# A decoder layer on one core: DVE takes over small steps of the first batch and the causal mask of two batches

## The chip, the cores and the metric

The kernel runs on one core of a Trainium2 chip. TensorE (PE in the profile) multiplies matrices and writes to the PSUM banks; VectorE (DVE) and ScalarE (ACT) read those banks; GpSimd (POOL) works on SBUF alone; SyncE (SP) only issues transfers. Each engine carries out its own list of instructions in the order in which it is written, and they wait for one another by semaphores. The metric is the device time of one execution in microseconds (us), the median of three runs.

## The reference, cut to what matters

Four sequences (batches) of 256 tokens, 256 wide, go through one decoder layer: causal self-attention with rotary positions, cross-attention to a context of 256 tokens, and a mixture of 8 experts of which 2 are taken for a token, beside a shared expert.

```python
x = x + rms(softmax(where(causal, rope(q) @ rope(k).T / 4, -inf)) @ v @ w_proj)      # 16 heads of 16, 4 key heads, q k v from layernorm(x)
x = x + softmax(rmsnorm(q2) @ rmsnorm(k2).T / 4) @ v2 @ o_w + o_b                    # 16 heads, keys from ctx
x = x + shared_expert(layernorm(x)) + sum(top-2 gate_e * expert_e(layernorm(x)))      # silu(gate) * up, then down
```

A float32 product is made of three products of a high and a low part ("_h", "_l" in the names), and a score of an attention head of bfloat16 parts stacked in the contracted dimension.

## The kernel before, in words

The work of one batch b is cut into named steps, and PLAN (line 42 on) lists, for each of the five engines, the steps in the order in which it carries them out; `x_m3.1` is head 3 of the cross-attention maxima of batch 1. Four batches are in flight at staggered stages, so the order in PLAN sets everything that happens around the change. BANKS says which of seven PSUM banks each step of TensorE writes (the eighth, Y, gathers the down projections), and a step that takes a bank waits until the last reader has emptied it.

The steps that the change and the prediction speak of:

- `self_m` (TensorE line 1122 on, DVE line 896 on): the scores of a self-attention head, rows by query, so that the maximum of a row can be taken before the exponential. TensorE first writes the causal mask into the two diagonal blocks with a product of the identity and the mask (line 1133), then adds the scores (lines 1134 and 1135). Only the blocks that are not wholly masked are made: 128 columns for the first 128 queries, 256 for the others. DVE takes the maxima of the three 128 wide blocks with one reduction (line 904), and after eight heads joins two of them (line 911).
- `self_neg` on POOL cuts eight heads' maxima into three bfloat16 parts, `self_nm` turns them on TensorE, DVE copies them out (line 917), and SP places them with a transfer as more rows of the queries (QT<-mT). Then `self_s` makes the scores again, less their maxima and with the mask, ACT takes the exponential (line 654), and `self_v` multiplies by the values. `x_m`, `x_nm`, `x_s` and `x_v` are the same for cross-attention.
- `qkv`, `q_hi`, `q_rest`, `q_mid`, `q_low` and the same for `k`: queries and keys are rotated (DVE, then a sum on POOL, line 724), cut into three bfloat16 parts (rest and low on POOL, lines 508 and 516), and turned on TensorE or by a transfer.
- `W0` to `W19`: the pieces of the weights in the order of the list `pieces` (line 450 on): a transfer to a staging buffer, the high part on ACT, the low part on POOL (line 719).
- `F`, `Fa`, `Fb`, `cb`, `M`, `A`, `D`: the 14 chunks of 128 hidden units of the experts. F: gate and up (PE line 1063). ACT: tanh. Fa, Fb: line 1027 and 1032 on DVE. M: the weight of the expert for the token (POOL line 765; chunks 11 to 13 are the shared expert and have none). A: high part on ACT (line 690) and low part on POOL (line 759). D: down into Y (line 1281). CHUNKS says in which order the 14 come: 13, 11, 12, then 0 to 10.
- `y_out` adds Y to x (DVE line 1036) and `store` writes 256 KB of a batch to memory.
- `warm` (line 1285): products that nobody reads, in places where TensorE waits for others; WARM gives their numbers, 78 in all.
- `r0` to `r14` are the router's small steps on DVE.

The lines that matter most, the DVE part of `self_m`:

```python
V.tensor_reduce(mx[:, :, h], ps[:, 0:3 * P].rearrange("p (b k) -> p b k", k=P), AX.X, ALU.max)
```

Of the kernel before, what the change touches and what calls it, by code (L numbers as in the profile page):

```python
# [32 lines left out]
WIDE = 72  # L33
VW = 32
# [9 lines left out]
        warm0.0 ln0_T.0 warm1.0 qkv0.0 qkv1.0 warm2.0 self_T0.0 self_Tk.0 self_T1.0 self_T2.0 self_T3.0 self_m0.0 self_m1.0 self_m2.0 self_m3.0  # L44
        self_m4.0 ln0_T.1 self_m5.0 self_m6.0 self_m7.0 self_m8.0 self_m9.0 self_m10.0 self_m11.0 ctx_k.0 self_m12.0 self_nm0.0 self_m13.0 self_m14.0
        qkv0.1 self_m15.0 qkv1.1 ctx_v.0 self_s0.0 self_nm1.0 self_s1.0 self_s2.0 self_s3.0 self_s4.0 self_s5.0 self_s6.0 self_s7.0 self_v0.0
        self_s8.0 self_s9.0 self_s10.0 self_s11.0 self_s12.0 self_s13.0 self_v1.0 self_s14.0 self_T0.1 self_s15.0 self_Tk.1 self_v2.0 self_T1.1
        self_m0.1 self_m1.1 self_m2.1 self_m3.1 self_v3.0 self_m4.1 self_m5.1 self_m6.1 self_m7.1 ln0_T.2 self_m8.1 self_o0.0 self_o1.0 self_m9.1
        self_m10.1 self_m11.1 self_y.0 qkv0.2 qkv1.2 self_m12.1 self_m13.1 self_m14.1 self_m15.1 self_proj.0 ctx_k.1 self_nm0.1 warm3.0 self_s0.1
        self_s1.1 self_s2.1 self_nm1.1 self_s3.1 self_s4.1 self_s5.1 self_s6.1 self_s7.1 ln1_T.0 self_v0.1 self_s8.1 self_s9.1 xq.0 self_s10.1  # L50
        self_v1.1 self_s11.1 self_s12.1 self_s13.1 self_s14.1 self_s15.1 self_Tk.2 self_v2.1 warm4.0 x_T0.0 x_T1.0 self_v3.1 x_m0.0 x_m1.0 x_m2.0
        x_m3.0 x_m4.0 x_m5.0 x_m6.0 self_o0.1 self_o1.1 x_m7.0 x_m8.0 x_m9.0 x_m10.0 x_m11.0 x_m12.0 x_nm0.0 x_m13.0 x_m14.0 x_m15.0 warm5.0 x_s0.0
        x_s1.0 x_s2.0 x_s3.0 self_T0.2 self_y.1 x_s4.0 x_s5.0 x_s6.0 x_s7.0 x_v0.0 x_nm1.0 self_proj.1 self_T1.2 x_v1.0 self_m0.2 x_s8.0 x_s9.0
        x_s10.0 x_s11.0 x_s12.0 x_s13.0 x_s14.0 x_s15.0 self_m1.2 x_v2.0 self_m2.2 self_m3.2 self_m4.2 self_m5.2 self_m6.2 self_m7.2 x_v3.0 self_m8.2
        self_m9.2 ctx_v.1 self_nm0.2 x_o0.0 x_o1.0 ln0_T.3 self_m10.2 self_m11.2 self_m12.2 self_m13.2 x_y.0 ctx_k.2 qkv0.3 qkv1.3 self_m14.2
        self_m15.2 self_s0.2 self_s1.2 self_s2.2 self_s3.2 x_proj.0 self_s4.2 ln1_T.1 self_s5.2 self_nm1.2 self_s6.2 self_v0.2 self_s7.2 xq.1
        self_v1.2 self_s8.2 self_s9.2 self_s10.2 self_s11.2 ln2_T.0 self_s12.2 self_s13.2 self_s14.2 self_s15.2 self_Tk.3 self_v2.2 F0.0 F1.0 x_T0.1
        x_T1.1 F2.0 x_m0.1 x_m1.1 x_m2.1 x_m3.1 x_m4.1 gl.0 D0.0 D1.0 x_m5.1 x_m6.1 F3.0 x_m7.1 x_m8.1 x_m9.1 x_m10.1 self_v3.2 x_m11.1 x_m12.1
        x_nm0.1 self_o0.2 D2.0 x_m13.1 self_o1.2 x_m14.1 x_m15.1 x_s0.1 x_s1.1 x_s2.1 x_s3.1 self_T0.3 x_s4.1 x_s5.1 x_nm1.1 self_y.2 x_v0.1 self_m0.3
# [1304 lines left out]
```

## Time and profile before

| what | us |
|---|---|
| three runs, median (lowest to highest) | 338.74 (338.31 to 339.48) |
| the profiled execution | 339.31 |
| its span, from the first to the last instruction | 336.6 |
| PE busy, of 2945 matmuls | 317.5 |
| DVE busy | 241.8 |
| ACT busy | 193.2 |
| POOL busy | 187.2 |

The rows stem from one profiled execution; what an engine is said to be busy is the time covered by its instructions. Consecutive instructions of one engine overlap a little, so that the distance between two starts is less than a duration, above all on PE, where a row of 0.28 us is followed by the next after 0.11 to 0.12 us.

### The profile page before, as it was taken

How to read it: one execution, taken by the hardware profiler on the slowest of the kernel's cores; microseconds unless marked ns; L12 is line 12 of the kernel's file. 1: busy time of each engine (PE TensorE's matmuls, PEld its weight loads, DVE VectorE, ACT ScalarE, POOL GpSimd, SP SyncE). 2: the span in 40 equal slices, each digit the busy share in tenths (PEclk: the TensorE clock that was granted, in tenths of full speed). 3: DMA queues.
4: the chain of work that ended last, by engine and by line, in shares of the span. 5: the costliest groups of instructions: out<-in, count | busy, mean ns of one | idle time of the engine just before them, and what ended most of it. 6: DMA issues, size and time to landing. Idle time of an engine off the chain costs nothing.

```text
span 336.6 us, 8098 instructions
## 1 busy us (share of the span) xinstructions
PE 317.5 (94%) x2945; PEld 264.0 (78%) x2946; DVE 241.8 (72%) x645; ACT 193.2 (57%) x434; POOL 187.2 (56%) x328
## 2 busy tenths in 40 slices
PE   6999789897999999899999999999999999999993
PEld 2578557564567788577988999789998889999993
DVE  5489499569949979995977899845996737455431
...
PEclk9999999999899999999999999999999999999999
...
DMA packets 40587, 19.99 MB, mean 59 GB/s; under 512 B 33004, under 2 KB 38860, under 8 KB 40548
## 3 DMA queue, kind: packets, MB, share of 16 engines
...
q14 instruction: 16, 0.13, 0.1%
...
## 4 chain that ended last, share of the span: by engine, by line
PE 66%; DVE 16%; POOL 8%; issue 5%; ACT 3%; DMA 2%; POOLq 0%; DVEq 0%; ACTq 0%
PE bank L1063 27%; PE bank L1281 10%; PE bank L1205 7%; DVE mx L904 5%; PE bank L1145 3%; DVE mx L906 3%; PE bank L1086 2%; PE bank L1120 2%; PE bank L1182 2%; PE bank L1183 2%; DVE xn L829 2%; PE bank L1176 2%; PE bank L1268 2%; PE bank L1292 1%; PE bank L1178 1%
## 5 line engine op out<-in xcount | busy, mean ns | idle before, releaser
L654 ACT ACTIVATE prob<-bank 128x384 f32<-128x384 f32 (+1 forms) x128 | 62.0, 552 | 20.1 <-PE bank L1183 9.8
L759 POOL TENSOR_TENSOR act_l<-stage,act_h 128x256 fp32r<-128x256 f32 (+1 forms) x56 | 41.1, 738 | 36.1 <-ACT act_h L690 36.1
L765 POOL TENSOR_TENSOR stage<-stage 128x256 f32<-128x256 f32 x44 | 32.5, 739 | 25.4 <-DVE stage L1032 19.6
L1027 DVE SCALAR_TENSOR_TENSOR stage<-stage,bank 128x256 f32<-128x256 f32 (+1 forms) x56 | 23.2, 416 | 30.0 <-ACT stage L676 29.5
L906 DVE TENSOR_REDUCE mx<-bank 128x2 f32<-128x512 f32 x64 | 40.7, 679 | 1.2 <-PE bank L1145 1.2
L690 ACT CAST act_h<-stage 128x256 fp32r<-128x256 f32 (+1 forms) x56 | 22.6, 407 | 28.0 <-POOL stage L765 13.3
L676 ACT ACTIVATE stage<-bank 128x256 f32<-128x256 f32 (+1 forms) x56 | 21.5, 387 | 28.8 <-PE bank L1063 14.5
L1281 PE MATMUL bank<-wd_h,act_h 128*128 128x256 f32 (+1 forms) x112 | 33.9, 303 | 1.8 <-POOL act_l L759 1.8
L904 DVE TENSOR_REDUCE mx<-bank 128x3 f32<-128x384 f32 x64 | 31.9, 550 | 4.6 <-PE bank L1135 4.5
L1063 PE MATMUL bank<-fT_h,wg_h 128*128 128x256 f32 (+1 forms) x112 | 33.9, 303 | 0.2 <-DVE mx L906 0.2
L1281 PE MATMUL bank<-wd_l,act_h 128*128 128x256 f32 (+1 forms) x112 | 31.6, 282 | 0.0
L1281 PE MATMUL bank<-wd_h,act_l 128*128 128x256 f32 (+1 forms) x112 | 31.5, 282 | 0.0
L1063 PE MATMUL bank<-fT_l,wg_h 128*128 128x256 f32 (+1 forms) x112 | 31.4, 280 | 0.0
L1063 PE MATMUL bank<-fT_h,wg_l 128*128 128x256 f32 (+1 forms) x112 | 31.4, 280 | 0.0
L1063 PE MATMUL bank<-fT_h,wu_l 128*128 128x256 f32 (+1 forms) x112 | 31.3, 280 | 0.0
L1063 PE MATMUL bank<-fT_h,wu_h 128*128 128x256 f32 (+1 forms) x112 | 31.3, 279 | 0.0
L1063 PE MATMUL bank<-fT_l,wu_h 128*128 128x256 f32 (+1 forms) x112 | 31.2, 279 | 0.0
L1281 PEld LDWEIGHTS bank<-wd_h,act_h 128*128 128x128 f32 (+1 forms) x112 | 21.1, 189 | 3.6 <-ACT act_h L690 2.5
L1032 DVE SCALAR_TENSOR_TENSOR stage<-stage,bank 128x256 f32<-128x256 f32 (+1 forms) x56 | 23.0, 414 | 1.1
L500 DVE COPY oT<-bank 128x256 f32<-128x256 f32 x32 | 13.4, 419 | 13.4 <-PE bank L1205 12.9
L1063 PEld LDWEIGHTS bank<-fT_h,wg_h 128*128 128x128 f32 (+1 forms) x112 | 20.9, 187 | 1.3 <-issue 0.6
L1145 PE MATMUL bank<-KT_x,QT 96*128 96x256 bf16 x128 | 20.3, 280 | 1.3 <-DVE mx L906 1.0
...
## 6 DMA issues: line engine op xcount, KB each, us to landing
...
```

Source lines behind the costliest of these rows:

```text
L654: A.activation(prob[:, prob_turn[kind + "_s", b, h], 0:width], banks[kind + "_s", b, h][:, 0:width], ACT.Exp, scale=HD ** -0.5)\
L690: A.copy(act_p[0][0:r, m % 2], act[0:r, m % 2]).then_inc(ah_ready.sem, 1)
L759: L.tensor_tensor(act_p[1][0:r, m % 2], act[0:r, m % 2], act_p[0][0:r, m % 2], ALU.subtract).then_inc(al_ready.sem, 1)
L765: L.tensor_tensor(act[:, n % 2], act[:, n % 2], cb[:, c // 2 % 2, c % 2 * S:(c % 2 + 1) * S], ALU.mult).then_inc(fc_ready.sem, 1)
L904: ins = V.tensor_reduce(mx[:, :, h], ps[:, 0:3 * P].rearrange("p (b k) -> p b k", k=P), AX.X, ALU.max)
L906: ins = V.tensor_reduce(mx[:, 0:TT, h], two(ps[:]), AX.X, ALU.max)
L1027: V.scalar_tensor_tensor(part, part, 1.0, g, ALU.add, ALU.mult).then_inc(fa_ready.sem, 1)
L1032: V.scalar_tensor_tensor(part, part, 0.5, u, ALU.mult, ALU.mult).then_inc(fb_ready.sem, 1)
L1063: ins = e.matmul(out, lhs[i][:, c, lcols], rhs[j][:, c, rcols], start=n == 0, stop=n == len(todo) - 1, skip_group_check=True)
L1145: ins = e.matmul(banks["x_m", b, h][:, t * S:(t + 1) * S], QT[0:SW, h, tile(t)], KT_x[0:SW, h, :], start=True, stop=True, skip_group_check ...
L1205: ins = e.matmul(o, v, p, start=kt == 0, stop=kt == TT - 1, skip_group_check=True, tile_position=(0, VW * j))
L1281: ins = e.matmul(two(Y[:])[:, t], act_p[ai][0:r, m % 2, tile(t)], wd[wi][0:r, c, :], start=m == 0 and t == 0 and i == 0, stop=m == NCH - 1 ...
```

## The change

1. The first batch's `W0` low part, the sum of the rotation (`rot0.0`, `rot1.0`), `q_rest` and `q_low` go from POOL to DVE. So do, at the other end, the low parts `A12.3` and `A13.3` of the last two chunks of batch 3.
2. In batches 2 and 3 (b >= SCANNED) TensorE writes no mask in `self_m`. DVE runs over the bank backward with two `tensor_tensor_scan`s, which keep a running maximum and add the mask's value to it at each step, and write back into the bank; the value at the first column of a block row is the maximum, and a copy takes two of them per head. The join of line 911 falls away there.
3. CHUNKS ends with the shared chunk 12 instead of 10, so that the last chunk needs no M. `y_out` and `store` are cut into two halves of 128 tokens.
4. The first batch's context is loaded early into the buffer oT instead of rot2. The pieces k_img_w and v_img_w come before w_proj and q_w. `masks` is loaded first.
5. PLAN, BANKS and WARM are new: WARM has 84 products. Small buffers are packed into one; the topf buffer lies on gt.

```diff
+SCANNED = 2
...
-CHUNKS = [NCH - 1] + list(range(NEC, NCH - 1)) + list(range(NEC))
+CHUNKS = [NCH - 1] + list(range(NEC, NCH - 2)) + list(range(NEC)) + [NCH - 2]
...
-WARM = (12, 8, 23, 12, 15, 8,)
+WARM = (12, 7, 21, 2, 9, 6, 14, 10, 3,)
...
-        W_QKV, W_PROJ, W_Q, W_K, W_V, W_O = range(1, 7)
+        W_QKV, W_K, W_V, W_PROJ, W_Q, W_O = range(1, 7)
...
+                if (kind, b, g) == ("self", 0, 0):
+                    e.wait_ge(*cl_ready(b, 1))
                 copy(oT[:, g], banks[kind + "_v", b, g][:, 0:S]).then_inc(oT_ready[kind].sem, 1)
...
             def store(b):
-                sp.wait_ge(*x3_ready(b, 1))
-                sp.dma_start(out_v[b], x[:, b]).then_inc(out_done.sem, 16)
+                for t in range(TT):
+                    sp.wait_ge(*x3_ready(b, t + 1))
+                    sp.dma_start(out_v[b][:, t], x[:, b, t]).then_inc(out_done.sem, 16)
...
-                    if kind == "self":
+                    if kind == "self" and b < SCANNED:
                         ins = V.tensor_reduce(mx[:, :, h], ps[:, 0:3 * P].rearrange("p (b k) -> p b k", k=P), AX.X, ALU.max)
+                    elif kind == "self":
+
+                        if (b, h) == (SCANNED, 0):
+                            e.wait_ge(masks_loaded, 32)
+                        for c0, c1 in ((0, P), (P, 3 * P)):
+                            part = ps[:, c0:c1][:, ::-1]
+                            ins = V.tensor_tensor_scan(part, part, mask_row[:, S + c0 - c1:][:, ::-1], MASKED, ALU.max, ALU.add)
+                        ins.then_inc(head_scan.sem, 1)
+                        e.wait_ge(*head_scan(b - SCANNED, h + 1))
+                        ins = V.tensor_copy(mx[:, 0:TT, h], ps[:, 0:2 * P].rearrange("p (t k) -> p t k", k=P)[:, :, 0])
...
             def ffn_add(b):
                 e.wait_ge(*down_done(b, NCH))
-                V.tensor_tensor(x[:, b], two(Y[:]), x[:, b], ALU.add).then_inc(x3_ready.sem, 1)
+                for t in range(TT):
+                    V.tensor_tensor(x[:, b, t], two(Y[:])[:, t], x[:, b, t], ALU.add).then_inc(x3_ready.sem, 1)
...
-                e.matmul(diagonal(ps), identb[:], mask_q[:].unsqueeze(1).to_broadcast([P, 2, P]), start=True, stop=False, skip_group_check=True)
-                e.matmul(ps[:, 0:P], QT[0:SW, h, 0:P], KT_s[0:SW, h // GQ, 0:P], start=False, stop=False, skip_group_check=True)
-                e.matmul(ps[:, P:3 * P], QT[0:SW, h, P:S], KT_s[0:SW, h // GQ, :], start=False, stop=True, skip_group_check=True)\
+                masked = b < SCANNED
+                if masked:
+                    e.matmul(diagonal(ps), identb[:], mask_q.unsqueeze(1).to_broadcast([P, 2, P]), start=True, stop=False, skip_group_check=True)
+                e.matmul(ps[:, 0:P], QT[0:SW, h, 0:P], KT_s[0:SW, h // GQ, 0:P], start=not masked, stop=not masked, skip_group_check=True)
+                e.matmul(ps[:, P:3 * P], QT[0:SW, h, P:S], KT_s[0:SW, h // GQ, :], start=not masked, stop=True, skip_group_check=True)\
```

Of the new PLAN, these stretches matter. In batch 1, `self_nm0.1` now stands on DVE behind `self_m10.1` instead of behind `self_m15.1`. In batch 2, DVE:

```
 x_nm1.0 self_y.1 x_v0.0 self_m0.2 self_m1.2 self_m2.2 self_m3.2 x_v1.0 self_m4.2 x_v2.0 self_m5.2 ln0n.3 self_m6.2 self_m7.2 x_v3.0 self_m8.2
 ln0_T.3 x_d0.0 self_m9.2 x_o0.0 self_m10.2 self_nm0.2 self_m11.2 x_d1.0 x_o1.0 self_m12.2 self_m13.2 ctx_v.1 self_m14.2 x_y.0 self_m15.2 qkv0.3
 qkv1.3 self_nm1.2 self_proj.1 self_add.1 x_proj.0 self_v0.2 ln1s.1 ln2s.0 ln1n.1 self_v1.2 ln2n.0 ln1_T.1 self_v2.2 self_Tk.3 ln2_T.0 xq.1
 self_v3.2 lg.0 xq_norm.1 self_d0.2 self_d1.2 self_o0.2 self_o1.2 Fa0.0
```

And in batch 3, TensorE:

```
 self_m0.3 D2.0 self_m1.3 self_m2.3 cb1.0 F5.0 x_v3.1 cb2.0 F6.0 x_o0.1 self_m3.3 self_m4.3 self_m5.3 cb3.0 D3.0 x_o1.1 cb4.0 cb5.0 D4.0 F7.0
 D5.0 self_m6.3 F8.0 x_y.1 self_m7.3 self_m8.3 D6.0 ctx_v.2 x_proj.1 ln1_T.2 self_nm0.3 D7.0 self_m9.3 ctx_k.3 self_m10.3 F9.0 self_m11.3 F10.0
 D8.0 self_m12.3 self_m13.3 F11.0 self_s0.3 F12.0 xq.2 self_m14.3 self_m15.3
```

## Rows read from the trace of the kernel before

**Rows 1.** The page, part 1: busy time of each engine.

```profile
PE 317.5 (94%) x2945; PEld 264.0 (78%) x2946; DVE 241.8 (72%) x645; ACT 193.2 (57%) x434; POOL 187.2 (56%) x328
```

**Rows 2.** The page, part 4: the chain that ended last, by engine and by line.

```profile
PE 66%; DVE 16%; POOL 8%; issue 5%; ACT 3%; DMA 2%; POOLq 0%; DVEq 0%; ACTq 0%
...
PE bank L1063 27%; PE bank L1281 10%; PE bank L1205 7%; DVE mx L904 5%; PE bank L1145 3%; DVE mx L906 3%; PE bank L1086 2%; PE bank L1120 2%; PE bank L1182 2%; PE bank L1183 2%; DVE xn L829 2%; PE bank L1176 2%; PE bank L1268 2%; PE bank L1292 1%; PE bank L1178 1%
```

**Rows 3.** Busy time by stretch: window, its length, busy of PE, weight load, DVE, ACT, POOL.

```profile
40.00:60.00 20.00, 17.84 (x160) 12.97 (x158) 18.95 (x47) 11.33 (x22) 16.96 (x24) 1.00 0.70 179
...
92.70:127.80 35.10, 33.68 (x352) 26.77 (x350) 27.83 (x75) 25.34 (x58) 18.77 (x36) 1.00 0.25 62
...
127.80:206.10 78.30, 76.77 (x759) 65.64 (x758) 66.23 (x170) 48.13 (x110) 37.80 (x71) 1.00 0.21 36
...
252.00:333.20 81.20, 79.41 (x700) 74.47 (x698) 41.55 (x134) 39.05 (x96) 43.87 (x65) 1.00 0.02 8
```

**Rows 4.** Timeline of DVE: the stretch of batch 2's maxima: start, duration, instruction, idle before.

```profile
99.48 2.88 DVE L904 TENSOR_REDUCE mx<-bank 128x3 f32<-128x384 f32 x6
...
127.78 0.74 DVE L1027 SCALAR_TENSOR_TENSOR stage<-stage,bank 96x256 f32<-96x256 f32 x2
```

**Rows 5.** Groups of instructions on DVE and PE: count, busy, mean ns, idle before.

```profile
L904 DVE TENSOR_REDUCE mx<-bank 128x3 f32<-128x384 f32 x64 | 31.9, 550 | 4.6 <-PE bank L1135 4.5
...
L906 DVE TENSOR_REDUCE mx<-bank 128x2 f32<-128x512 f32 x64 | 40.7, 679 | 1.2 <-PE bank L1145 1.2
...
L876 DVE SCALAR_TENSOR_TENSOR kr<-kr,rrms,rows 128x256 f32<-128x256 f32 x8 | 5.9, 783 | 0.3 <-POOL rrms L753 0.2
...
L1032 DVE SCALAR_TENSOR_TENSOR stage<-stage,bank 128x256 f32<-128x256 f32 x52 | 21.5, 416 | 1.1
...
L856 DVE COPY V_s<-bank 128x64 f32<-128x64 f32 x8 | 1.7, 213 | 0.0
...
L508 DVE TENSOR_TENSOR kr<-kr,stack 128x256 f32<-128x256 f32 x8 | 3.9, 493 | 1.4 <-ACT stack L626 1.4
```

**Rows 6.** Timeline of TensorE: a mask and its scores, batch 0's first F, a step of values.

```profile
20.39 0.27 PE L1133 MATMUL bank<-mask_q,identb 128*128 128x256 bf16 x1
...
20.51 0.22 PE L1134 MATMUL bank<-KT_s,QT 96*128 96x128 bf16 x1
...
124.50 0.36 PE L1063 MATMUL bank<-fT_h,wg_h 128*104 128x256 f32 x1
...
136.41 0.84 PE L1205 MATMUL bank<-prob,V_s 128*17 128x256 f32 x16
```

**Rows 7.** Timeline of POOL: first batch's small steps.

```profile
12.19 2.11 POOL L724 TENSOR_TENSOR rot<-rot 128x320 f32<-128x320 f32 x2 [0.44 <-DVE rot L853]
...
17.40 0.56 POOL L516 TENSOR_TENSOR stack_k<-rot,stack_k 128x64 bf16<-128x64 f32 x2
```

**Rows 8.** The chain of waits, 28 to 62 us: start, duration, what.

```profile
30.81 1.38 POOL wo_l L719 x2
...
53.99 1.41 DVE mx L904 x3
...
58.57 2.46 DMA QT<-mT
```

**Rows 9.** The page, part 2: granted clock; and the stretch in which it fell.

```profile
PEclk9999999999899999999999999999999999999999
...
84.00:86.00 2.00, 2.00 (x9) 0.95 (x8) 2.00 (x5) 0.85 (x2) 2.00 (x4) 0.50 0.03 8
```

**Rows 10.** Timeline of the last chunks, all engines.

```profile
328.21 0.74 POOL L765 TENSOR_TENSOR stage<-stage 128x256 f32<-128x256 f32 x1
...
329.22 0.42 DVE L1032 SCALAR_TENSOR_TENSOR stage<-stage,bank 128x256 f32<-128x256 f32 x1
...
331.40 0.72 POOL L759 TENSOR_TENSOR act_l<-stage,act_h 128x256 fp32r<-128x256 f32 x1 [0.52 <-ACT act_h L690]
...
332.26 0.36 PE L1281 MATMUL bank<-wd_h,act_h 128*128 128x256 f32 x1 [0.99 <-POOL act_l L759]
```

More of the change, by code:

```diff
@@ L43 @@
     "tensor": """
[L44 to L59, printed above, removed]
@@ new lines @@
+        warm0.0 ln0_T.0 warm1.0 qkv0.0 qkv1.0 warm2.0 self_T0.0 self_T1.0 self_Tk.0 self_T2.0 self_T3.0 self_m0.0 self_m1.0 self_m2.0 self_m3.0
+        self_m4.0 self_m5.0 self_m6.0 ln0_T.1 ctx_k.0 self_m7.0 self_m8.0 self_m9.0 self_m10.0 self_m11.0 qkv0.1 self_m12.0 self_m13.0 self_nm0.0
+        qkv1.1 self_m14.0 self_m15.0 ctx_v.0 self_s0.0 self_s1.0 self_nm1.0 self_s2.0 self_s3.0 self_s4.0 self_s5.0 self_s6.0 self_v0.0 self_s7.0
+        self_s8.0 self_s9.0 self_s10.0 self_s11.0 self_s12.0 self_v1.0 self_s13.0 self_s14.0 self_s15.0 self_Tk.1 self_v2.0 warm3.0 self_T0.1
@@ new lines @@
+        self_T1.1 self_v3.0 self_m0.1 self_m1.1 self_m2.1 self_m3.1 ln0_T.2 self_o0.0 self_o1.0 self_m4.1 self_m5.1 self_y.0 qkv0.2 qkv1.2 self_m6.1
+        self_m7.1 self_m8.1 self_m9.1 self_m10.1 self_proj.0 ctx_k.1 self_nm0.1 self_m11.1 self_m12.1 self_m13.1 self_m14.1 self_m15.1 warm4.0
+        self_s0.1 self_s1.1 self_s2.1 self_s3.1 self_s4.1 self_s5.1 self_s6.1 self_s7.1 self_v0.1 ln1_T.0 self_nm1.1 warm5.0 xq.0 self_s8.1 self_s9.1
+        self_s10.1 self_s11.1 self_v1.1 self_s12.1 self_s13.1 self_s14.1 self_s15.1 self_Tk.2 self_v2.1 warm6.0 x_T0.0 x_T1.0 self_v3.1 x_m0.0 x_m1.0
@@ new lines @@
+        self_T1.3 x_v0.1 cpt.0 x_s8.1 x_s9.1 x_s10.1 cb0.0 F3.0 x_v1.1 x_s11.1 F4.0 x_s12.1 x_s13.1 x_s14.1 x_s15.1 x_v2.1 self_m0.3 D2.0 self_m1.3
+        self_m2.3 cb1.0 F5.0 x_v3.1 cb2.0 F6.0 x_o0.1 self_m3.3 self_m4.3 self_m5.3 cb3.0 D3.0 x_o1.1 cb4.0 cb5.0 D4.0 F7.0 D5.0 self_m6.3 F8.0 x_y.1
+        self_m7.3 self_m8.3 D6.0 ctx_v.2 x_proj.1 ln1_T.2 self_nm0.3 D7.0 self_m9.3 ctx_k.3 self_m10.3 F9.0 self_m11.3 F10.0 D8.0 self_m12.3
+        self_m13.3 F11.0 self_s0.3 F12.0 xq.2 self_m14.3 self_m15.3 self_s1.3 D9.0 D10.0 self_s2.3 self_s3.3 self_s4.3 self_s5.3 self_s6.3 self_s7.3
@@ L694, in router_exp @@
                 A.activation(gt[:, 1], gt[:, 0], ACT.Exp).then_inc(gate_exp.sem, 1)
+            e.wait_ge(warm_ready, 1)
+            A.copy(small[:, 7:8], prob[:, 0, 0:1])
             program("scalar", {
```

266 lines of the change are left out of this document (142 added, 124 removed).

## The prediction, made before the result was known

> **What bounds the kernel now.** I read the busy times first: PE 317.5 of 336.6 us, DVE 72%, ACT and POOL 57% and 56% [rows 1]. The chain of waits puts 66% on PE, but 16% on DVE and 8% on POOL [rows 2]. The table by stretch tells where: in 40 to 60 us DVE is busy 18.95 of 20, between 92.7 and 127.8 us 27.83 of 35.1, while from 127.8 us on PE leaves out 1.5 us in 78.3 and after 252 us 1.8 in 81.2 [rows 3]. So there are two parts. Until F0.0 at 124.5 us [rows 6] the end is set by DVE, by POOL's queue and by transfers; each us won or lost there moves all that follows. Behind it the products come without a pause, and the end moves by what PE has to do, as long as nobody keeps it waiting. The last 4 us are a chain of POOL steps [rows 10]. All sums are made against the span of 336.6 of the profiled execution, which took 339.31; the median of the runs is 0.57 lower, 338.74, and I carry differences over to it.
>
> **Head, minus 0.3.** POOL works on batch 0's sums, rests and low parts from 12.19 to 17.96 us without a break [rows 7]. Now q's go to DVE: two sums (POOL 2.11 for both), two rests, two low parts, at 0.49 each for a 128x256 form there [rows 5], beside k's on POOL. The chain then runs through ACT's casts, which stay, so of the 2 us or so that POOL loses only some 0.3 shows. Bounds: minus 1.0 (no cast in between) and plus 0.7 (DVE's ln0s.1 now stands ahead of qkv0.0 and waits for the second x_load). W0's low part on DVE, two instructions of 128x384 (estimate 0.6 each from the 0.49), lies in DVE's wait for ACT's cast of xT. The first batch's context goes to oT; the wait that guards it stands ahead of DVE's copy of self_v0.0, behind sixteen maxima, and the low part is now POOL's second step, so it costs nothing; without that cover DVE's queue, the maxima of batch 1 first, would wait. On SP the three x_loads pass W1, which is W_K's piece and not needed before batch 0's maxima are under way. The memset and the packed buffers: nothing.
>
> **Batches 0 and 1, minus 3.1.** (a) In the chain, POOL's W5 (wo_l, 1.38 us at 30.81) stands between the maxima and the rotated sum [rows 8]. It moves behind qkv0.1, qkv1.1 and k_rest0.1: minus 1.4. (b) From 53.99 the chain is batch 1's last maxima on DVE, then self_nm0.1, and the transfer QT<-mT of 2.46 us [rows 8]. Now the copy stands ahead of five maxima of 0.47 each, 2.35 us, so the transfer starts earlier and the maxima cover it. In front of self_s0.1 there now stand those maxima's scores and nine warm products, so I take 1.7 of 2.35. What is then late is ACT: sixteen exponentials in a row. Bounds of (a) and (b) together: 0 and minus 4.5. WARM has six products more, 1.3 us at 0.21 each; they lie in waits, and that is their price if the cover goes. The clock was 0.5 in 84 to 86 us (1.2 of 2.4 GHz), where PE did warm products in a wait for the maxima, and 1.00 otherwise [rows 9]; I count no change.
>
> **What a scan costs.** No row shows a DVE instruction that steps backward, writes to a bank, or needs the last element's result. Reductions of 384 and 512 elements take 550 and 679 ns: 1.01 ns per element and 0.16 fixed [rows 5]. Six in a row take 2.88 us [rows 4], so one follows another after 0.47, that is 0.08 fixed. From below: two scans of 128 and 256 elements at that pace take 0.55, and the copy, which waits until the second has ended, 0.2 (the 64 element copy takes 0.21 whole [rows 5]): 0.75 per head, 0.28 above the 0.47 of today. From above: the slowest form, 783 ns for 256 elements with two tensors read [rows 5], is 2.4 ns per element: 0.93 + 0.16 + 0.2 = 1.3, 0.83 above today. I take 2 ns per element, 0.77 + 0.16 + 0.2 = 1.13, or 0.66 more per head: nearer to the upper end, because the chained element, the second input and the write of 384 results can each only add. (The form of rows 5 with two inputs and 256 results takes 416 ns; a scan like it is the lower end.)
>
> The Trainium skill, "DVE: opcode table, instruction layouts, handler registers and perf-mode slots", section "Datapath and trigger behaviour", says that the built-in tensor_tensor_scan passes its result back to an earlier stage and runs at half throughput. No row before shows it; by the paced reduction of rows 5 half throughput would be 2.0 ns per element, and with the full pace instead the whole sum below would be the cheap scan's of the rivals.
>
> **Batch 2, plus 4.4.** On DVE, from x_v0.0 at about 92.7 to Fa0.0 at 127.78 [rows 4], 27.83 of 35.1 us are busy [rows 3]. Sixteen heads add 10.6. Moved in ahead of Fa0.0: the copy of self_v3.2, two reciprocals and two self_o, 1.3; moved out: xq_rest, xq_low and ctx_k.2, 2.0. Net 9.9. Of the 7.3 us idle I let 5.5 be used, as the scans m0 to m3 now stand in the waits for x_v1.0: 4.4 us stick out. Bounds with the scan's: minus 1.7 (0.28 for each head) and plus 9 (0.83, and 2 us less of the idle time used). The 16 masks saved on PE are worth nothing here, as DVE is late.
>
> **Behind F0.0, minus 2.6.** A mask takes 0.12 of PE, from the start at 20.39 to that at 20.51 [rows 6]; batch 3's sixteen make 1.8 to 1.9. self_v3.2 (at 136.41, 0.84 [rows 6], 0.77 to the next) now comes ahead of F0.0, so PE has 2.6 us less left. CHUNKS and the two halves of y_out change no number of products.
>
> **Batch 3, plus 1.0.** Between self_m0.3 and self_m15.3 the new PE list holds eight F (12 products of 0.117, 1.4 each), seven D (0.7), four projections of 12 products (ctx_v.2, x_proj.1, ctx_k.3, xq.2: 5.6), the scores at 0.17 and small ones: 24.5 us by my count. DVE's has 16 heads at 1.13 (18.1), eight pairs Fa, Fb (5.6) and a dozen others: 33.2. DVE is 8.7 longer. PE can be ahead by its seven banks, 4 to 5 us of DVE's work, and 4.2 show. Against that, some 3.2 of the PE pauses of today in 127.8 to 206.1 and around lie where the new list has work. Bounds: minus 1 and plus 8.7.
>
> **The end, minus 1.4.** Today the last M but one begins at 328.21, and one more M and ACT's and POOL's steps bring the last low part at 331.40 and the last D at 332.26 [rows 10]. The new last chunk has no M, and its low part is DVE's: DVE is free after Fb13 at 329.22 + 0.42 [rows 10], does A12 and A13 at 0.49 each [rows 5], to about 330.7; D12 (0.7) ends at 330.9, D13 starts there. minus 1.4; bounds minus 1.8 and minus 0.5. Two halves of y_out cost a fixed 0.08 more, and the second, smaller transfer lands no later: 0.
>
> **Sum.** minus 0.3, 3.1, plus 4.4, minus 2.6, plus 1.0, minus 1.4 = minus 2.0: span 334.6, median 338.74 - 2.0 = 336.7.
>
> **Rivals.**
> DVE becomes the bound in batch 3 (slower). The place is PE's waits for banks between F5.0 and F12.0. For it: DVE has 33.2 us to do there against PE's 24.5, and F's banks are emptied by the same queue as the scans. Against: seven banks of lead. It decides once less than about 5 us of the 8.7 are absorbed; with none absorbed or given back the term is 8.7 instead of 1.0: minus 2.0 + 7.7 = 344.4.
> Cheap scan (faster). At 0.75 per head batch 2 adds 4.5 - 0.7 - 5.5 = minus 1.7, and batch 3's excess, 26.8 against 24.5, is absorbed and the pauses are given back, minus 0.9 for 1.0: minus 2.0 - 6.1 - 1.9 = minus 10.0, 328.7. For it: every two-input form but one runs at 1 ns per element. Against: the chained element.
> The front gains don't come: ACT's exponentials in batch 1 end as late as now, and the casts set the head. Then minus 2.0 + 3.4 = plus 1.4, 340.1. For it: ACT is on both paths. Against: the chain of rows 8 names POOL and the transfer, not ACT.
>
> **How the numbers follow.** Forecast 0.45, DVE-bound 0.25, cheap scan 0.17, no front gain 0.13. About 0.3% (1.0 us) is what a measurement tells from no change. The forecast's own spread (scan 1.0 to 1.25 per head, 331 to 341) gives 0.35 of its 0.45 to faster, 0.06 to same and 0.04 to slower; cheap scan is faster; DVE-bound is slower but for 0.02; no front gain splits 0.03, 0.05, 0.05. Faster 0.55, same 0.13, slower 0.32. The range of 329 to 344.5 holds the forecast and most of both outer cases.
>
> **What would show it.** The scans' mean: 0.34 + 0.60 us of pace or so at 2 ns per element (0.42 and 0.68 whole), 0.29 and 0.42 if cheap. Fa0.0 at 127.8 - 0.3 - 3.1 + 4.4 = 128.8. self_nm0.1's transfer ahead of the last maxima of batch 1. The idle time of PE's F and self_m steps that ends with DVE's scan or Fb: 4 us or so in batch 3, 9 if DVE is the bound. The last D 2.6 us behind the start of the last M, where today it is 332.26 - 328.21 = 4.05 behind the last but one, which is the same chunk's turn. The forecast is wrong if Fa0.0 comes after 131 or before 126, or if PE's waits behind it exceed 6 us.

## The result, and the profile after

The changed kernel takes 351.81 us (median of 4 runs, 350.99 to 352.85); the kernel before took 339.11 on the same chip (338.31 to 340.96). The ratio is 1.0368, with a 95% interval of 1.0315 to 1.0421: slower by 12.7 us, where 2.0 us faster was forecast and the range ended at 344.5. The profiled execution has a span of 348.9 us against 336.6, a difference of 12.3, so the trace shows nearly all of it.

First the page of the changed kernel, its lines that answer to [rows 1], [rows 2] and [rows 9], and the group of the scans:

```profile
span 348.9 us, 8189 instructions
PE 324.1 (93%) x2920; PEld 263.2 (75%) x2920; DVE 262.8 (75%) x720; ACT 194.3 (56%) x435; POOL 184.4 (53%) x318
PEclk9999999998998999859999999999999999999999
PE 49%; DVE 29%; POOL 10%; ACT 6%; issue 4%; DMA 1%; DVEq 0%; POOLq 0%; ACTq 0%
...
L935 DVE TENSOR_TENSOR_SCAN bank<-bank,mask_row 128x128 f32<-128x128 f32 x64 | 32.0, 546 | 2.2 <-PE bank L1173 2.2
```

VectorE has 21.0 us more to do [rows 1], and its share of the chain went from 16% to 29% [rows 2]. TensorE issues 25 products fewer and is yet busy 6.6 us longer: some of them ran at a lower clock. The clock row is below 9 in four slices, where before it was so in one [rows 9]; one slice, at about 153 us, reads 5.

Then the table by stretch, which answers to [rows 3]. The columns are the window, its length, the busy time of PE, weight load, DVE, ACT and POOL, the granted clock, and the DMA share with GB/s:

```profile
40.00:60.00 20.00, 17.92 (x161) 14.00 (x162) 18.18 (x47) 11.83 (x23) 18.26 (x25) 1.00 0.67 151
92.10:131.10 39.00, 34.30 (x332) 24.51 (x328) 34.81 (x98) 22.45 (x49) 17.76 (x34) 0.96 0.26 55
131.10:140.60 9.50, 9.27 (x91) 9.21 (x88) 8.24 (x27) 6.08 (x17) 2.39 (x4) 1.00 0.30 57
140.60:150.90 10.30, 6.34 (x44) 3.45 (x42) 10.12 (x21) 4.94 (x13) 5.16 (x12) 0.76 0.01 3
150.90:164.90 14.00, 14.00 (x127) 9.72 (x128) 6.19 (x26) 9.54 (x19) 4.60 (x8) 0.81 0.01 3
165.00:196.30 31.30, 30.20 (x263) 27.41 (x262) 29.24 (x86) 14.23 (x31) 18.68 (x29) 1.00 0.27 52
196.30:218.70 22.40, 21.18 (x225) 18.45 (x222) 19.62 (x60) 14.86 (x39) 9.96 (x19) 1.00 0.05 15
```

F0.0 starts at 131.1 (before: 124.5 [rows 6]), and Fa0.0 at 134.63 (before: 127.78 [rows 4]). So 6.6 of the 12.3 us are there by F0.0. The next 6.7 come between it and F0.3, and the end gives 1.0 back, 0.7 of it up to the last D. The fourth line is the conspicuous one: from x_m0.1 (140.6) to x_s0.1 (150.9) VectorE is busy 10.12 of 10.30 us and TensorE 6.34. The line below it looks full at 14.00 of 14.00 us, but at a clock of 0.81: nearly 40% of that time is at 1.2 GHz.

For later comparison, the starts of some steps on TensorE, in us from the start of the span, in the kernels that carry the argument (the last five are experiments, told below). A step's start is that of its first product; in self_m and self_s it is the first product of scores, behind the mask where there is one:

| | before | after | order_only | scan_b3 | scan_only | graft | graft2 |
|---|---|---|---|---|---|---|---|
| self_s0.1 | 61.2 | 58.0 | 57.9 | 58.6 | 62.6 | 57.6 | 57.7 |
| x_s0.0 | 87.9 | 88.0 | 87.8 | 88.0 | 89.2 | 87.4 | 87.7 |
| self_m4.2 | 99.8 | 98.9 | 98.2 | 98.9 | 100.9 | 97.9 | 98.0 |
| self_m15.2 | 111.7 | 114.7 | 110.4 | 111.1 | 121.1 | 110.1 | 112.7 |
| F0.0 | 124.5 | 131.1 | 125.8 | 127.1 | 134.7 | 125.9 | 125.5 |
| x_m0.1 | 129.8 | 140.6 | 135.3 | 136.5 | 139.9 | 136.2 | 130.8 |
| x_s0.1 | 141.6 | 150.9 | 145.6 | 146.9 | 151.8 | 147.1 | 142.0 |
| F0.3 | 296.4 | 309.7 | 303.7 | 305.4 | 316.7 | 301.3 | 296.3 |
| D13.3 | 332.3 | 344.9 | 338.9 | 340.6 | 352.5 | 337.1 | 332.0 |

A timeline of VectorE shows one head after another in batch 2, with start, duration and instruction; a line with x2 is the short and the long scan of one head:

```profile
95.87 0.16 DVE L938 COPY mx<-bank 128x2 f32<-128x2 f32 x1
95.95 1.00 DVE L935 TENSOR_TENSOR_SCAN bank<-bank,mask_row 128x128 f32<-128x128 f32 x2
96.99 0.16 DVE L938 COPY mx<-bank 128x2 f32<-128x2 f32 x1
97.06 1.00 DVE L935 TENSOR_TENSOR_SCAN bank<-bank,mask_row 128x128 f32<-128x128 f32 x2
98.10 0.16 DVE L938 COPY mx<-bank 128x2 f32<-128x2 f32 x1
```

From copy to copy it is 1.12 us, against a forecast of 1.13; the two forms (128 and 256 elements) take 420 and 672 ns, so 1.97 ns per element and 0.17 us fixed. The price of the scan was the best term of the sum.

### The profile page after: what moved, and what is told of

Same layout as the page of the kernel before. It is cut to its first block, busy times and chain, and to the rows that moved or that the text cites. A ratio compares the mean times of both kernels' runs of the same rounds, so it can differ in the third digit from the quotient of the medians.

```text
span 348.9 us, 8189 instructions
## 1 busy us (share of the span) xinstructions
PE 324.1 (93%) x2920; PEld 263.2 (75%) x2920; DVE 262.8 (75%) x720; ACT 194.3 (56%) x435; POOL 184.4 (53%) x318
## 4 chain that ended last, share of the span: by engine, by line
PE 49%; DVE 29%; POOL 10%; ACT 6%; issue 4%; DMA 1%; DVEq 0%; POOLq 0%; ACTq 0%
PE bank L1099 21%; PE bank L1319 7%; DVE bank L935 6%; DVE mx L940 5%; PE bank L1243 5%; POOL wg_l L537 3%; PE bank L1220 2%; DVE mx L928 2%; PE bank L1156 2%; PE bank L1221 2%; PE bank L1183 2%; PE bank L1330 2%; PE bank L1122 2%; DVE xn L853 1%; PE bank L1306 1%
## 5 line engine op out<-in xcount | busy, mean ns | idle before, releaser
L692 ACT ACTIVATE prob<-bank 128x384 f32<-128x384 f32 (+1 forms) x128 | 61.3, 551 | 37.6 <-PE bank L1217 17.4
L553 POOL TENSOR_TENSOR act_l<-stage,act_h 128x256 fp32r<-128x256 f32 (+1 forms) x54 | 40.9, 758 | 30.9 <-ACT act_h L728 29.2
L940 DVE TENSOR_REDUCE mx<-bank 128x2 f32<-128x512 f32 x64 | 39.3, 681 | 0.7 <-PE bank L1183 0.6
L935 DVE TENSOR_TENSOR_SCAN bank<-bank,mask_row 128x128 f32<-128x128 f32 x64 | 32.0, 546 | 2.2 <-PE bank L1173 2.2
L1099 PE MATMUL bank<-fT_h,wg_l 128*128 128x256 f32 (+1 forms) x112 | 31.4, 280 | 0.0
L1319 PE MATMUL bank<-wd_l,act_h 128*128 128x256 f32 (+1 forms) x112 | 31.3, 280 | 0.0
L1319 PE MATMUL bank<-wd_h,act_l 128*128 128x256 f32 (+1 forms) x112 | 31.3, 280 | 0.0
L1099 PE MATMUL bank<-fT_l,wg_h 128*128 128x256 f32 (+1 forms) x112 | 31.3, 279 | 0.0
```

The source lines that it names most:

```text
L553: engine.tensor_tensor(act_p[1][0:r, m % 2], act[0:r, m % 2], act_p[0][0:r, m % 2], ALU.subtract).then_inc(al_ready.sem, 1)
L692: A.activation(prob[:, prob_turn[kind + "_s", b, h], 0:width], banks[kind + "_s", b, h][:, 0:width], ACT.Exp, scale=HD ** -0.5)\
L935: ins = V.tensor_tensor_scan(part, part, mask_row[:, S + c0 - c1:][:, ::-1], MASKED, ALU.max, ALU.add)
L940: ins = V.tensor_reduce(mx[:, 0:TT, h], two(ps[:]), AX.X, ALU.max)
L1099: ins = e.matmul(out, lhs[i][:, c, lcols], rhs[j][:, c, rcols], start=n == 0, stop=n == len(todo) - 1, skip_group_check=True)
L1319: ins = e.matmul(two(Y[:])[:, t], act_p[ai][0:r, m % 2, tile(t)], wd[wi][0:r, c, :], start=m == 0 and t == 0 and i == 0, stop=m == NCH - 1 ...
```

## Experiments

Each ratio is to the kernel before, run beside the experiment; its median was 338.97 to 339.45 us in these sessions. Medians of two sessions can differ by most of 1 us without a cause in the kernel: warm_less, told below, has the span of the changed kernel (348.9) and a median 0.8 lower. So differences are given by the medians and by the spans of the traces where they disagree.

### What the scans cost, and what the order costs

**order_only**, the new lists without scans:

```
-SCANNED = 2
+SCANNED = 4
```

> The changed kernel with no scan at all: TensorE adds the mask to the scores in all four batches, as before, and VectorE reduces 384 elements per head; every list of steps, the banks, the warm products and the end stay as changed. It tells the scans from the new order. Theory S (the scans' 0.65 us per head, 20.8 us more of VectorE, are what made the kernel slower): F0.0 comes some 6 us earlier than 131.1, batch 3 gives back 4 more, the 32 masks cost 2 to 3 us of TensorE: 340 to 343. Theory O (the new order loses by itself, whatever the masks cost: POOL's weight parts ahead of self_neg1.1, batch 1's cross maxima in one run of their own with the clock at 0.50 behind them, DVE's queue): the order was made around long scans, so taking them away gives only their part of batch 2, 347 or more, and the clock stays at 0.50 for 8 us or more somewhere between 135 and 156.

It took 344.79 us, ratio 1.0154 (1.0107 to 1.0201). So the order alone costs 5.3 us, and the scans in that order 7.0 (351.81 - 344.79); by the spans of the traces (336.6, 342.9 and 348.9) it is 6.3 and 6.0. The measurement fell between the two theories: neither has it alone. The stretches of theory O were there, as its trace shows (columns as above):

```profile
125.80:135.30 9.50, 9.27 (x90) 9.18 (x87) 8.24 (x27) 6.03 (x16) 2.39 (x4) 1.00 0.29 55
135.30:145.60 10.30, 6.14 (x44) 3.45 (x41) 10.09 (x21) 4.99 (x13) 5.15 (x12) 0.82 0.02 4
145.60:160.30 14.70, 14.57 (x128) 9.98 (x129) 6.28 (x27) 9.54 (x19) 4.60 (x8) 0.78 0.01 3
```

The pause of 4 us and the low clock behind it stand here as in the changed kernel, with no scan anywhere. They belong to the order.

**scan_b3**, the scans in batch 3 alone (`SCANNED = 3`).

> The changed kernel with the scans in batch 3 alone; in batch 2 TensorE adds the mask again. It splits the scans' share by batch. Theory S: batch 2's scans are worth the 6.5 us that F0.0 lost, batch 3's about 4: 345 to 346, F0.0 at 125. If batch 3's scans are the dear ones (DVE 33 us against 24.5 of TensorE there): 349 or more. Theory O: 349 or more too, but with F0.0 after 129.

It took 346.20 us, ratio 1.0185 (1.0136 to 1.0233), 0.2 above theory S's 345 to 346, though with F0.0 at 127.1 and not at its 125. Batch 2's scans are worth 5.6 us in the changed kernel (351.81 - 346.20), or 4.4 by the spans (348.9 - 344.5). Batch 3's are worth 1.4 at most: of its 1.7 us over order_only at D13.3, 1.3 stand already at F0.0 in this pair of traces, ahead of every scan.

**scan_only**, the order of before with the scans of batches 2 and 3 (its small buffers packed as in the change, for space):

```
+                    elif kind == "self":
+                        for c0, c1 in ((0, P), (P, 3 * P)):
+                            part = ps[:, c0:c1][:, ::-1]
+                            ins = V.tensor_tensor_scan(part, part, mask_row[:, S + c0 - c1:][:, ::-1], MASKED, ALU.max, ALU.add)
...
+                masked = b < SCANNED
```

> The kernel before, in its own order, with one thing of the change: batches 2 and 3 mask and reduce by the two scans and the copy, and TensorE issues no mask for their maxima. Theory S: DVE has 10.4 us more in each of two stages whose idle time is 4.9 of 19.3 (92.7 to 112) and 7.1 of 31.2 (146.1 to 177.3), so 5.5 and 3.3 stick out, less 1.9 of masks saved where TensorE is the bound: about 346, between 344 and 350. Theory O: the scans are absorbed by the banks and the waits, 342 or less, and nearly all of the loss of the change is its order.

It took 357.5 us, ratio 1.0524 (1.0474 to 1.0573): 18 us, beyond theory S. Its stretches of batch 2's and batch 3's maxima, self_m0 to self_s0:

```profile
96.10:121.40 25.30, 18.52 (x140) 13.66 (x137) 23.36 (x63) 10.57 (x21) 10.78 (x20) 0.87 0.39 73
156.10:185.20 29.10, 22.89 (x185) 17.21 (x182) 22.60 (x73) 12.66 (x26) 8.33 (x15) 0.82 0.25 47
```

These stretches take 16.9 and 18.6 us in the kernel before (95.1 to 112.0 and 146.1 to 164.7, by the starts of the same steps), so scans for which no room was made cost 8.4 and 10.5 us, about as much as they add to VectorE (0.65 for each of 16 heads, 10.4). Idle time elsewhere in the stage absorbed little of them; that it lies at other places of VectorE's list is my reading. The clock is below 1.00 in both (0.87 and 0.82), as TensorE waits, and no run tells its share. Against this the new order is good at what it was made for: in batch 3 it hides nearly all of it.

### Where the order loses

**keep_clock** and **keep_clock2**: products that nobody reads, into the bank that the next real product overwrites.

```
+                keep(e, banks["x_m", b, h], 2 if b == 1 and h > 1 else 0)     # keep_clock2: 1
...
+                    if (kind, b, h) == ("x", 1, 0):
+                        keep(e, ps, 12)                                       # keep_clock2: 11
```

> The changed kernel with products that nobody reads put into TensorE's waits: two of 128x512 ahead of each head's x_m of batch 1 from the third on, twelve ahead of x_s0.1, all into the bank that the real product then overwrites. In the changed kernel TensorE waits for VectorE's reductions from 142 to 151 us, the clock falls to 0.50 at 146 and stays there until 156. Theory C (the clock costs: 5 us of scores and transposes at half pace): the clock stays at 1.00, self_m0.3 comes 2.2 us earlier than 164.9, and the time is 349.6. Theory N (ScalarE's exponentials and the router's steps on VectorE set x_s.1, whatever the clock): the clock stays up and the time does not move, 351.8 within 0.7.

> As keep_clock, with less filling: one product of 128x512 ahead of each head's x_m of batch 1 from the third on, eleven ahead of x_s0.1. With two and twelve x_s0.1 came 2.2 us later than without (153.1 for 150.9), and the stage behind it was 2.3 us shorter (11.7 for 14.0 us up to self_m0.3), so the filling may have paid out as much as the clock gave back. Theory C: with x_s0.1 at 150.9 and the clock at 1.00, self_m0.3 comes at 162.7 and the time is 349.6. Theory N (the stage is as long as ScalarE and VectorE make it): self_m0.3 stays at 164.9, 351.8. If one product per head is too little to hold the clock, it falls as before.

The first took 350.99 (1.0355, 1.032 to 1.039): the clock stayed up, and the time fell by 0.8 only, next to theory N's 351.8 within 0.7 and far from theory C's 349.6. But x_s0.1 came at 153.1 instead of 150.9, because the twelve products ended later than the transfer, and the stage behind it took 11.7 us instead of 14.0. The second took 350.01 (1.0331, 1.0269 to 1.0394), with x_s0.1 at 150.4. In its trace the two stretches are:

```profile
140.10:150.40 10.30, 10.29 (x69) 6.05 (x67) 10.10 (x21) 4.94 (x13) 5.15 (x12) 1.00 0.01 3
150.40:163.00 12.60, 11.56 (x128) 8.03 (x128) 6.15 (x26) 9.53 (x19) 4.61 (x8) 1.00 0.01 3
```

The same steps now take 12.6 us instead of 14.0 up to self_m0.3, and the last D comes at 342.9 for 344.9. Of the 2.0 us, 0.5 were there at F0.0 (130.6 for 131.1), so the trace gives the clock 1.5; the medians differ by 1.8, and their intervals overlap. Theory C holds, for a size of 1.5 to 1.8 us; the first run hid it, because its filling cost as much as it returned.

**graft** and **graft2** have no scans, and take the change's lists up to one place and those of before from there on; both keep the end of the change in batch 3. graft changes over behind self_v3.2 of batch 2, graft2 behind self_m7.2:

```
-CHUNKS = [NCH - 1] + list(range(NEC, NCH - 2)) + list(range(NEC)) + [NCH - 2]
+EARLY = [NCH - 1] + list(range(NEC, NCH - 1)) + list(range(NEC))
+LATE = [NCH - 1] + list(range(NEC, NCH - 2)) + list(range(NEC)) + [NCH - 2]
+def chunks(b):
+    return LATE if b == B - 1 else EARLY
```

> No scans; the steps of the change's order up to self_v3.2 of batch 2 (head, batches 0 and 1, batch 2's self attention), behind that the order of before, with its chunks in batches 0 to 2, and the end of the change in batch 3. Against the kernel order_only it changes only what stands behind F0.0. If the order's loss lies behind F0.0 (by the landmarks of order_only 6.0 of its 7.3 us at F0.3), this gives 339 to 340. If the loss is made ahead of it (the cross queries' projection xq.1 comes 7 us later in the new order, so x_m0.1 stands 9.5 us behind F0.0 instead of 5.3), 342 or more.

> As graft, but the change's order only up to self_m7.2 of batch 2; from there on the order of before, so xq.1 stands where it stood. At that place order_only was 1.5 us ahead of before (self_m4.2 at 98.2 for 99.8). If this lead is carried through and the end gives its 0.6: 337 to 337.5, faster than both. The rival: what stands behind (ScalarE's and VectorE's queues in batch 2) is no earlier for it: 338.8, as the end alone.

graft took 342.78 (1.0105, 1.0061 to 1.0150), the expectation's second case: with the order of before from F0.0 on, x_m0.1 still stands 10.3 us behind F0.0, where before it is 5.3. graft2 took 338.02 (0.9972, 0.9949 to 0.9996), 1.1 us faster than before, between its two cases, and the fastest of all. Where the 1.1 us come from is open: the end alone gave 0.6 (tail_only, below), and the lead of 1.9 us at self_m4.2 is a lag of 1.0 at self_m15.2 and at F0.0. The two differ by 4.8 us and by one stretch of the lists. First graft, then graft2, from F0.0 to x_m0.1:

```profile
125.90:136.20 10.30, 7.44 (x57) 7.15 (x54) 6.61 (x16) 6.66 (x17) 2.72 (x6) 0.75 0.28 53
```

```profile
125.50:130.80 5.30, 5.30 (x57) 5.23 (x54) 4.74 (x13) 5.18 (x14) 0.82 (x2) 1.00 0.72 70
```

The same 57 products take 10.30 us in graft and 5.30 in graft2. Of the 5.0 us between them 2.9 are waiting, and 2.1 are more busy time at a clock of 0.75 (7.44 for 5.30). The projection xq.1 of the cross queries starts at 123.5 in graft and at 118.9 in graft2 (before: 117.9, changed kernel: 128.8), and the chain from it through VectorE and ScalarE to x_T0.1 has nothing left to hide behind. The longest wait of TensorE in that stretch of graft, by who waits for whom, with the total, the times and the longest:

```profile
PE bank L1159 <- DVE stack L529: 2.9, 1, 2.9
```

That is x_T0.1, the first transpose of the cross queries, waiting for their low part. The order of the change hides that chain under F1, F2, D0 and self_proj.2 (9.27 of 9.50 us busy, third line of the table after), and for that it has only D1.0 and x_nm0.1 beside the sixteen reductions of x_m.1. As I read it, the late xq.1 is paid either way, by waits here or there.

**xq_early** and **filled** tried to take this back in the changed kernel itself. In VectorE's list:

```
-... self_m12.2 self_m13.2 ctx_v.1 self_m14.2 x_y.0 self_m15.2 qkv0.3 qkv1.3 self_nm1.2 self_proj.1 self_add.1 ... ln1s.1 ... xq.1
+... self_m12.2 self_proj.1 self_m13.2 self_add.1 ctx_v.1 ln1s.1 self_m14.2 x_y.0 self_m15.2 ln1n.1 qkv0.3 qkv1.3 self_nm1.2 ln1_T.1 x_proj.0 self_v0.2 xq.1
```

> The changed kernel, scans and all, with the cross queries of batch 1 back at their place among batch 2's scores: VectorE adds self_proj.1 and takes ln1s.1 between the last four maxima instead of behind them, TensorE does ln1_T.1 behind x_proj.0 and xq.1 behind self_s7.2; ScalarE and POOL follow. graft and graft2 differ in the order from self_m7.2 to self_v3.2, xq.1 among it, and by 5.0 us at F0.3. Theory X (the late xq.1 alone): x_m0.1 comes at 136 instead of 140.6, the time falls by 3 to 5, to 347 to 349. The rival: TensorE has F1, F2, D0 and self_proj.2 in front of x_m0.1 anyway, so the queries wait for it and x_m.1 still runs alone: x_m0.1 2 us earlier at most (xq.1's own 1.4 us), and the same waits and the clock at 0.50 behind it, 351.

> As xq_early, and in addition the work that stood between F0.0 and x_m0.1 (F2.0 in part, self_o.2, gl.0, D0.0, self_y.2, self_proj.2) stands among batch 1's cross maxima, as in the order before. Theory X2 (the loss behind F0.0 is real work done too early, so that TensorE has none while VectorE reduces): TensorE's waits between F0.0 and self_m0.3 (5.0 us) fall below 2, the clock stays at 1.00 there, self_m0.3 comes at 160 to 161 instead of 164.9, the time is 347 to 348. The rival: VectorE's queue (self_o, self_y, r0 to r5 among the sixteen reductions) is the bound of the stage in either order: 350 or more.

They took 363.67 (1.0717, 1.0673 to 1.0762) and 365.95 (1.0800, 1.0755 to 1.0845). Both theories missed. With the scans, VectorE's queue gives ln1_T.1 and xq.1 their inputs so late that, placed earlier in TensorE's and ScalarE's lists, they stop the scores behind them: xq.1 itself starts at 130.0, later than in the changed kernel, self_s8.2 at 131.6 instead of 122.9, and F0.0 at 142.9 and 142.7. From F0.0 to self_m0.3 it is 35.5 and 36.8 us against 33.8 in the changed kernel, so the filling of x_m.1 brought nothing either. That the scans push VectorE's steps behind them is a reading, for these lists did not run without scans. What is shown is that this way of moving xq.1 forward costs 12 to 14 us.

**third_shared** had the chunks of batch 0 as before, with F3.0 and D2.0 among the cross maxima (`LATE if b else EARLY`, and one step later for M and A on POOL).

> The changed kernel with the chunks of batch 0 in the order of before (its third chunk a shared one, which needs no router weights), so that F3.0 and D2.0, 2.2 us of TensorE, can stand among batch 1's cross maxima as they did before; Fa3.0 and Fb3.0 stand behind x_m12.1 on VectorE; M and A of batch 0 one step later on POOL. Theory R (moving a shared chunk to the end took real work out of the one stretch of the middle in which TensorE waits for VectorE's reductions: this is a price of the shorter end): TensorE's waits between x_m0.1 and x_s0.1 fall from 4.2 by 2.2 us, the time falls by 2 to 3, to 349.3. The rival: VectorE has 0.84 us more ahead of the router, so the gain is spent there: 351 or more.

It took 369.98 (1.0886, 1.0834 to 1.0937) and is inconclusive. The lists that it needed put M and A one step later against ScalarE's and TensorE's in batch 3's stage, which took 40.9 us from self_m0.3 to self_m15.3 for 31.4; that swallows what it was to measure.

### The front

**warm_less**, three products instead of ten ahead of x_s0.0 (`WARM[7] = 3`).

> The changed kernel with 3 instead of 10 warm products ahead of x_s0.0. In its trace these ten take 3.85 us at the clock of 0.50 and end 1.6 us after the transfer QT<-mT has landed by its length elsewhere (84.2 + 2.2). Theory W (the warm products themselves are what x_s0.0 waits for): x_s0.0 comes at 86.6 instead of 88.0 and the time falls by 1 to 1.4, unless the clock then stays at 0.50 into the scores, which would give it back. The rival: x_s0.0 waits for the transfer, 88.0 and 351.8 as now.

x_s0.0 came at 86.4 for 88.0, so there the products were what the scores waited for. Yet the time was 350.98 (1.0347, 1.0301 to 1.0393) at the same span, and self_m15.2 started at 114.9 for 114.7. The 1.6 us were gone already at x_s7.0 (90.3 for 90.1), before the first scan, and self_m0.2 came at 92.6 for 92.1. The expectation had named the reason: the clock stayed at 0.50 into the scores. First the changed kernel, then warm_less:

```profile
88.00:90.00 2.00, 2.00 (x22) 1.51 (x21) 2.00 (x6) 1.61 (x4) 1.60 (x5) 1.00 0.53 182
90.00:92.00 2.00, 2.00 (x26) 1.22 (x26) 0.98 (x3) 1.53 (x3) 0.00 (x0) 1.00 0.53 184
```

```profile
88.00:90.00 2.00, 2.00 (x15) 1.36 (x14) 2.00 (x6) 1.51 (x4) 1.45 (x5) 0.50 0.60 185
90.00:92.00 2.00, 2.00 (x19) 1.45 (x20) 0.72 (x2) 0.45 (x2) 0.00 (x0) 0.71 0.50 161
```

TensorE is busy throughout in both and gets 34 products done for 48. So the run does not tell what an earlier x_s0.0 at full clock would be worth.

**neg_first**, POOL's and SP's lists in batch 1:

```
-... W8.0 self_proj.0 W9.0 qkv0.2 qkv1.2 ln1s.0 self_neg1.1 ... W11.0 xq.0
+... W8.0 self_proj.0 qkv0.2 qkv1.2 self_neg1.1 ln1s.0 W9.0 ... xq.0 W11.0
```

> The changed kernel with only POOL's and SP's lists touched in batch 1: POOL does self_neg1.1 and ln1s.0 ahead of W9's low part, and xq.0 ahead of W11's; SP issues self_nm1.1 ahead of the load of W11. It tests why x_s0.0 comes at 88.0 as before, although self_s0.1 comes 3.2 us earlier. Theory P (POOL's queue, 1.1 us for each half of a weight part, ate the gain): self_s8.1 comes at 63 instead of 66.0, x_m0.0 at 74 instead of 76.1, x_s0.0 at 86, and the time falls by about 2, to 349.8. Theory E (ScalarE's sixteen exponentials and the casts set the pace there): self_s8.1 may move, x_m0.0 and x_s0.0 stay within 0.5 of where they are, 351.8.

It took 356.56 (1.0531, 1.0482 to 1.0580), 4.7 more. self_s8.1 came at 70.0 for 66.0, x_s0.0 at 93.4 for 88.0 and F0.0 at 136.1 for 131.1: a delay ahead of batch 2 goes through its scans nearly whole. The chain of waits of this kernel names the cause:

```profile
66.60 0.73 SPq L574
...
67.38 3.45 DMA stage<-in_wu
...
70.85 0.02 ACT wu_h L611
```

With W9's low part later, the next loads came later too (two staging buffers), and ScalarE's cast of W11, which stands ahead of the scores' exponentials in its list, waited for the load. The diagnosis was wrong as well: the last maximum of batch 1's second half starts only at 60.24 in the changed kernel and POOL takes it up at 61.33, so at most 1 us was POOL's. It is late because VectorE does self_proj.0, self_add.0 and ln1s.0 between these maxima.

### The end

**tail_only**, the kernel before with the change's last chunk, low parts and halves of the output, in batch 3 alone:

```
+def chunks(b):
+    return LATE if b == B - 1 else EARLY
...
+                "A": act_low(e, V),
```

> The kernel before with only the end of the change, in batch 3 alone: its last chunk is a shared one (no M), the last two low parts are VectorE's, and output is added and stored in two halves. If the term of the prediction holds, 339.1 - 1.4 = 337.7, and the last D comes 2.6 to 3.0 us behind the start of the last M. The rival is that VectorE or ScalarE is as late as POOL was, or that the shorter end is spent again in the store: 339.1 within 0.5.

It took 338.82 against 339.45 (0.9985, 0.9960 to 1.0009): 0.6 us, not told from zero. Both of the term's claims can be read, first in the kernel before (from F0.3 to F13.3, and from there to the last D's end), then in this one:

```profile
296.40:326.60 30.20, 30.20 (x258) 30.04 (x259) 14.98 (x53) 13.95 (x36) 18.25 (x26) 1.00 0.03 10
326.60:333.10 6.50, 4.74 (x38) 4.30 (x36) 1.68 (x4) 1.79 (x5) 3.97 (x6) 1.00 0.00 0
```

```profile
295.70:327.30 31.60, 30.93 (x257) 30.15 (x258) 15.46 (x54) 14.19 (x36) 19.04 (x27) 1.00 0.03 10
327.30:332.30 5.00, 4.61 (x38) 4.28 (x36) 2.45 (x6) 1.67 (x5) 1.72 (x3) 1.00 0.00 2
```

The end is 1.5 us shorter, as forecast. But the stretch ahead of it, of the same steps, is 1.4 longer and no longer full. A shared chunk needs no router weights, and as I read the lists the one that went to the end had covered the router's steps: F3.3 starts 2.1 us behind F2.3 before (302.6, 304.7) and 5.4 here (302.1, 307.5), behind cpt.3 and the six cb.3. No run took this alone.

## Why the prediction was wrong, by its own steps

By the landmarks, the forecast and the trace are 14.3 us apart (minus 2.0 and plus 12.3). Up to F0.0 it is 5.6 (plus 1.0 forecast, plus 6.6 came), from there to F0.3 it is 8.3 (minus 1.6 and plus 6.7), and the end is 0.4.

**Head, minus 0.3: too small.** self_m0.0 starts at 18.3 for 19.9 and self_s0.0 at 29.5 for 31.0, so 1.5 us, outside the bound of 1.0.

**Batches 0 and 1, minus 3.1: the step that failed ahead of F0.0.** self_s0.1 comes 3.2 us earlier (58.0 for 61.2), where head and this term together said 3.4. That is luck in part: 1.5 of it is the head's, so this term gave 1.7 there. Transfer self_nm0.1 is issued at 55.6, ahead of the last maxima, as the text asked. But the second half of the maxima is ready later than before (self_s8.1 at 66.0 for 65.1), x_m0.0 leads by 0.9 (76.1 for 77.0), and at x_s0.0 nothing is left (88.0 for 87.9), where ten warm products at a clock near 0.50 hold the scores. The prediction worked out a gain at self_s0.1 and carried it whole to the end; its rival "the front gains don't come" is right in what came of them. The scans have no part in this: x_s0.0 is at 87.8 in order_only too. That kernel is ahead again at self_m4.2 and self_m15.2 by 1.6 and 1.3 us, which I put down to the new place of batch 2's first maxima, and is 1.3 behind at F0.0, of which self_v3.2, moved ahead, explains 0.8.

**What a scan costs: right**, 1.12 for 1.13 us. The cheap scan is out. The Trainium skill, "DVE: opcode table, instruction layouts, handler registers and perf-mode slots", section "Datapath and trigger behaviour", says half throughput, and the trace agrees: 1.97 ns per element against 1.01 for the reduction [rows 5].

**Batch 2, plus 4.4: right in size.** The scans of this batch are worth 5.6 us by the medians and 4.4 by the spans; at F0.0 the changed kernel stands 5.3 behind order_only and 4.0 behind scan_b3. That holds 4.4 as well as it can be told. The stage from self_m0.2 to F0.0 has 39.0 us where before it had 29.4 (95.1 to 124.5), part of it work moved in. So 4.8 to 6.0 of the 10.4 us that sixteen scans add lay in idle time or in room made for them; the sum had 5.5 and 0.7 for these.

**Behind F0.0, minus 2.6: the step that failed most.** TensorE's products were counted, and the order was taken to run without a pause because the old one did [rows 3]. order_only, which issues batch 3's masks as before, needs 6.0 us more than before from F0.0 to F0.3 (177.9 for 171.9), though self_v3.2 had gone ahead. What the runs showed in its place: xq.1 projected late, x_m.1 nearly alone beside VectorE's reductions, and a clock that fell. graft and graft2 differ by 4.8 us, and their traces by 5.0 from F0.0 to x_m0.1. How much of order_only's 6.0 each of these makes, and how much the moved shared chunk, no run splits.

**Batch 3, plus 1.0: right in size, by a wrong count.** 24.5 of TensorE against 33.2 of VectorE was forecast; the trace has 30.20 and 29.24 busy of 31.3 us there. The terms that the prediction names for TensorE add up to 24.4 already, so the small steps (cb, x_v, x_o and others) were taken at next to nothing. VectorE was not the longer one by 8.7 us, and 4 us of waits were named where 1.1 came. That the scans of this batch cost 1.4 or less, near the 1.0, is luck. The rival of this place, VectorE as the bound of batch 3, is out, though its 344.4 is the nearest number: a time alone does not prove its mechanism.

**The clock: no change was counted**, and behind x_m0.1 1.5 to 1.8 us came, by keep_clock2.

**The end, minus 1.4: right at the end, wrong in the sum.** POOL's last M, VectorE's last low part and the last D in the changed kernel, to be held against [rows 10]:

```profile
342.18 0.73 POOL L789 TENSOR_TENSOR stage<-stage 128x256 f32<-128x256 f32 x1
...
344.19 0.43 DVE L553 TENSOR_TENSOR act_l<-stage,act_h 128x256 fp32r<-128x256 f32 x1 [0.24 <-ACT act_h L728]
...
344.88 0.28 PE L1319 MATMUL bank<-wd_h,act_h 128*128 128x256 f32 x1
```

The last D starts 2.7 us behind the last M (2.6 was forecast). What moving the chunk took from the router's cover was not counted; with it the end is worth 0.1 in tail_only's trace and 1.0 in that of the changed kernel.

**The tests named beforehand** gave: Fa0.0 at 134.63, after 131, so the forecast was wrong by its own mark; TensorE's idle time from F0.0 to the last D 7.5 us, over the 6 that were the limit:

```profile
131.10:344.90 213.80, 206.27 (x1883) 183.36 (x1880) 154.85 (x446) 115.64 (x271) 103.49 (x169) 0.98 0.12 25
```

By medians the order costs 5.3, the scans of batch 2 5.6 and those of batch 3 1.4, and by spans 6.3, 4.4 and 1.6. These are differences along one row of kernels and add up to the whole by construction; that is no test of them. The forecast gave the scans plus 4.4, 1.0 and minus 1.8 for the masks, plus 3.6 (measured 7.0 or 6.0), and the order minus 5.6 (measured plus 5.3 or 6.3). Three quarters of the miss or more is the order.

What stays open is whether an earlier xq.1 is to be had beside the scans, and at what price: graft and graft2 differ in the whole stretch from self_m7.2 to self_v3.2, of which xq.1 is the part that the waits name, and the two kernels that moved it in the changed order broke something larger. How much of third_shared's loss belongs to the shared chunk is open too.
